# Expert chosen without the exponential, closing turns reordered, last token tiles selected in one pass

### Which function is being tuned?

```python
# x: 6250 x 256; 100000 edges (src, dst), sorted by dst; 8 experts, hidden 1024
def gnn(feat, W1, W2, b, src, dst):
    t1 = feat @ W1
    msg = t1[src] + feat[src] * feat[dst] @ W2
    msg = msg / (sqrt(out_deg[src]) * sqrt(out_deg[dst]))[:, None]
    agg = segment_sum(msg, dst)
    embed = leaky_relu(where(in_cnt > 0, t1 + agg, 0) + b, 0.01)
    return embed / max(norm(embed), 1e-12)

def ffn(x, W1, b1, Wg, bg, Wd, bd):
    H = gelu(x @ W1 + b1)                    # exact gelu
    probs = softmax(H @ Wg + bg)
    assign = argmax(probs)                   # one expert a row
    return sum over e of where(assign == e, probs[:, e] * (H @ Wd[e] + bd[e]), 0)

x = x + gnn(layernorm(x), ...)
x = x + ffn(layernorm(x), ...)
```

### What was edited?

1. The expert of a row is chosen from the logits less their maximum (the largest is zero) in place of the exponential. `choose` stands right behind the logits; the reciprocal of the sum and the row number move to `positions`, one turn later. On TensorE `rank` stands ahead of the token transposes.
2. The five turns without edges have an order of their own (`closing` on TensorE, other places on ScalarE and GpSimd): the token transposes stand ahead of `gates_back` and the expert product, the copy of the transposed tokens ahead of the tile's gelu. Token tiles 37 to 41 put their hidden layer into the banks that the edges used.
3. The tiles 41 to 55 are selected by one pass (`select_last`), by expert in order, with the count of tiles that each expert needs; `select` loses its branch for them, and the tail has no selection.

```diff
+TIE = -2.0 ** -25
...
+        def hidden_banks(j):
+            return bkA if (J1 <= j < J0 or late(j) and not other(j)) else bkH
...                                                            # SyncE, fetch
-                sp.wait_ge(sel_ready, j + 1)
+                sp.wait_ge(sel_ready, min(j + 1, J0))
...                                                            # ScalarE, loop
+                if i >= NI and has(t - 1):
+                    tile_xt(t - 1)
                 if j is not None and j > 0:
                     token_gelu(j - 1)
-                if has(t - 1):
+                if i < NI and has(t - 1):
                     tile_xt(t - 1)
                 if has(t + 1):
                     tile_head(t + 1)
+                if i >= NI:
+                    token_copy(j)
...
-                if j is not None:
+                if j is not None and i < NI:
                     token_copy(j)
...                                                            # VectorE
             def choose(t):
-                dve.wait_ge(exp_done, t + 1)
-                dve.reciprocal(xc[t % 4][:, 2 * D:2 * D + 1], esum)
-                dve.tensor_copy(xc[t % 4][:, 2 * D + 1:ROW].bitcast(I32), tid_i[:, t:t + 1])
-                loop_own(dve.scalar_tensor_tensor(key, ex8, 1.0, rank8[:, :], ALU.is_ge, ALU.mult))
+                dve.wait_ge(exp_in, t + 1)
+                loop_own(dve.scalar_tensor_tensor(key, lgd, TIE, rank8[:, :], ALU.is_ge, ALU.mult))
...
             def positions(t):
+                dve.wait_ge(exp_done, t + 1)
+                dve.reciprocal(xc[t % 4][:, 2 * D:2 * D + 1], esum)
+                dve.tensor_copy(xc[t % 4][:, 2 * D + 1:ROW].bitcast(I32), tid_i[:, t:t + 1])
...
+            def select_last():
+                by_k = lambda a: a.unsqueeze(2).to_broadcast([P, NB2, EX])
+                by_e = lambda a: a.unsqueeze(1).to_broadcast([P, NB2, EX])
+                k = iota_f[:, 0:NB2]
+                dve.tensor_scalar(pk, k, float(P), None, ALU.mult)
+                loop_own(dve.tensor_tensor(left8, filled, taken, ALU.subtract))
+                dve.scalar_tensor_tensor(lim8, filled, -float(P), region[:, :], ALU.add, ALU.max)
+                loop_own(dve.tensor_scalar(left8, left8, float(P - 1), None, ALU.add))
+                loop_own(dve.tensor_copy(tiles8_i, left8))
+                loop_own(dve.tensor_scalar(tiles8_i, tiles8_i, 7, None, ALU.arith_shift_right))
+                loop_own(dve.tensor_copy(tiles8, tiles8_i))
+                loop_own(dve.tensor_tensor_scan(upto8, ones[:, 0:EX], tiles8, 0.0, ALU.mult, ALU.add))
+                loop_own(dve.tensor_tensor(from8, upto8, tiles8, ALU.subtract))
+                dve.tensor_tensor(ge1_ke, by_k(k), by_e(upto8), ALU.is_ge)
+                dve.tensor_tensor(ge0_ke, by_k(k), by_e(from8), ALU.is_ge)
...
+                dve.tensor_copy(pairs[:, 0, :], base_k)
+                dve.tensor_copy(pairs[:, 1, :], e_k).then_inc(sel_ready, 1)
...
+                dve.tensor_copy(skip_i[:, :], skip_k)
...                                                            # VectorE, body
-                if j is not None:
+                if j == J0 - 1:
+                    select_last()
+                elif j is not None:
                     select(j)
...
                     take_logits(t - 2)
+                    choose(t - 2)
...
-                if has(t - 2):
-                    choose(t - 2)
...                                                            # VectorE, tail
-            AHEAD = 5
-            for j in range(J0, J0 + AHEAD):
-                select(j)
             for j in range(J0 - 1, NJ):
                 split(j)
-                if J0 + AHEAD <= j + AHEAD + 1 < NJ:
-                    select(j + AHEAD + 1)
...                                                            # TensorE, body
-                if j is not None:
-                    transpose_tok(j)
                 if has(t - 2):
                     rank(t - 2)
                 if j is not None:
+                    transpose_tok(j)
                     hidden2(j)
...                                                            # TensorE, turns 49 to 53
+            def closing(i):
+                t, j = i - LATE, slot_at(i)
+                if has(t):
+                    transpose_fu(t, False)
+                if has(t - 1):
+                    transpose_xn(t - 1)
+                if has(t - 2):
+                    gates(t - 2)
+                if has(t):
+                    embed(t, False)
+                if has(t - 1):
+                    hidden(t - 1)
+                transpose_tok(j)
+                if has(t - 2):
+                    gates_back(t - 2)
+                expert(j - 1)
+                if has(t - 2):
+                    rank(t - 2)
+                hidden2(j)
```

More of the change, by code:

```diff
@@ L69 @@
 J0 = NV - LAG
+J1 = NT - LAG
+NB2 = NJ - J0 + 1
+TIE = -2.0 ** -25
 TS = 3
@@ L253, in build @@
         lg, lgd, ex8, key, place, placed, filled, taken, pend, skey = (cols8[:, q, :] for q in range(10))
-        pick8 = sb("pick8", [P, 3, EX])
-        soh, sbase, first8 = (pick8[:, q, :] for q in range(3))
+        pick8 = sb("pick8", [P, 2, EX])
+        soh, sbase = pick8[:, 0, :], pick8[:, 1, :]
+        last8 = acc1[:, 2048:2048 + 6 * EX].rearrange("p (q e) -> p q e", e=EX)
+        left8, tiles8, upto8, from8, at8, lim8 = (last8[:, q, :] for q in range(6))
+        tiles8_i = acc1[:, 2112:2112 + EX].bitcast(I32)
+        lastk = acc1[:, 2176:2176 + 6 * NB2].rearrange("p (q k) -> p q k", k=NB2)
+        pk, taken_k, base_k, e_k, skip_k, over_k = (lastk[:, q, :] for q in range(6))
+        lastke = acc1[:, 2304:2304 + 7 * NB2 * EX].rearrange("p (q k e) -> p q k e", q=7, e=EX)
+        at_ke, tb_ke, ge1_ke, ge0_ke, oh_ke, m1_ke, m2_ke = (lastke[:, q, :, :] for q in range(7))
         oneh_h = sb("oneh_h", [P, EX], BF16)
-        cols1 = sb("cols1", [P, 13])
+        cols1 = sb("cols1", [P, 11])
         lmax, esum, kmax, pos, valid, outside, pmax, smax = (cols1[:, q:q + 1] for q in range(8))
         sel_f = cols1[:, 8:10]
-        row_no, before, skip = (cols1[:, q:q + 1] for q in range(10, 13))
+        row_no = cols1[:, 10:11]
         idx_i = sb("idx_i", [P, 2], I32)
         sel_i = sb("sel_i", [P, 2 * NJ], I32)
-        skip_i = sb("skip_i", [P, NJ - J0 + 1], I32)
-        ids_i = sb("ids_i", [P, NJ - J0 + 1], I32)
+        skip_i = sb("skip_i", [P, NB2], I32)
+        ids_i = sb("ids_i", [P, NB2], I32)
         hf_main, hf_other = acc0[:, 0:KH * P], acc0[:, 1280:1280 + KH * P]
@@ L580, in _ @@
                 j = slot_at(i)
+                if i >= NI and has(i - 5):
+                    scatter_tok(i - 5)
                 if j is not None and j >= 2:
@@ L584, in _ @@
                     segment(i, 2)
-                if has(i - 5):
+                if i < NI and has(i - 5):
                     scatter_tok(i - 5)
@@ L704, in token_gelu @@
             def token_gelu(j):
-                banks, out_t = (bkA, hf_other) if other(j) else (bkH, hf_main)
+                banks, out_t = hidden_banks(j), hf_other if other(j) else hf_main
                 for b in (0, 1):
@@ L985, in select @@
                 loop_own(dve.tensor_scalar(soh, rank8[:, :], smax, None, ALU.is_equal))
[L986 to L999, removed]
+                loop_own(dve.tensor_tensor(sbase, soh, taken, ALU.mult))
+                dve.tensor_reduce(sel_f[:, 0:1], sbase, AX.X, ALU.add)
                 dve.tensor_scalar(sel_f[:, 1:2], smax, -1.0, float(EX), ALU.mult, ALU.add)
@@ L1002, in select @@
                 dve.tensor_copy(sel_i[:, 2 * j:2 * j + 2], sel_f).then_inc(sel_ready, 1)
+            def select_last():
[13 more added lines that the diff above has]
+                dve.tensor_tensor(ge0_ke, by_k(k), by_e(from8), ALU.is_ge)
+                loop_own(dve.scalar_tensor_tensor(at8, from8, -float(P), taken, ALU.mult, ALU.add))
+                loop_own(dve.tensor_tensor(at_ke, by_k(pk), by_e(at8), ALU.add))
+                dve.tensor_tensor(oh_ke, ge0_ke, ge1_ke, ALU.subtract)
+                loop_own(dve.tensor_tensor(tb_ke, at_ke, by_e(lim8), ALU.min))
+                dve.tensor_tensor(m2_ke, oh_ke, tb_ke, ALU.mult)
+                dve.tensor_reduce(e_k, ge1_ke, AX.X, ALU.add)
+                loop_own(dve.tensor_tensor(m1_ke, oh_ke, at_ke, ALU.mult))
+                dve.tensor_reduce(base_k, m2_ke, AX.X, ALU.add)
+                dve.tensor_scalar(e_k, e_k, float(EX - 1), None, ALU.min)
+                loop_own(dve.tensor_reduce(taken_k, m1_ke, AX.X, ALU.add))
+                pairs = sel_i[:, 2 * (J0 - 1):2 * NJ].rearrange("p (k a) -> p a k", a=2)
+                dve.tensor_copy(pairs[:, 0, :], base_k)
+                dve.tensor_copy(pairs[:, 1, :], e_k).then_inc(sel_ready, 1)
+                dve.tensor_scalar(over_k, k, upto8[:, EX - 1:EX], None, ALU.is_ge)
+                loop_own(dve.tensor_tensor(taken_k, base_k, taken_k, ALU.subtract))
```

(32 more changed lines are left out.)

### What does the profiler show before the change?

One profiled execution on the slowest core, in us unless ns is written; L12 is line 12 of the kernel. 1 busy time (PEld: TensorE's weight loads), 2 busy tenths in 40 slices (PEclk: granted clock), 3 DMA queues, 4 the chain that ended last, 5 costly groups with the idle time before them and its releaser, 6 DMA issues. The chain is left out here.

```text
span 1481.7 us, 36955 instructions
## 1 busy us (share of the span) xinstructions
PE 1010.3 (68%) x13197; PEld 900.3 (61%) x13197; DVE 922.0 (62%) x3239; ACT 812.1 (55%) x1863; POOL 914.3 (62%) x941
## 2 busy tenths in 40 slices
PE   6941355363558778686777877868677787865886
PEld 6941344352447667576666766767666676764775
DVE  9993365555556565665656656566565666556893
ACT  5881124456656655565556565555555555563543
POOL 6236775666677777777777777777777777211121
PEclk9999967666678897898988889888898888888898
DMA  7137753333344444544544445444544545311320
GB/s 228 42 119 233 230 174 95 96 102 96 100 129 135 129 146 129 144 132 135 148 122 144 134 139 147 123 146 126 146 142 124 145 128 145 82 46 57 87 82 3
DMA packets 102009, 185.60 MB, mean 125 GB/s; under 512 B 20890, under 2 KB 63477, under 8 KB 101829
## 3 DMA queue, kind: packets, MB, share of 16 engines
q0 software_dynamic: 44240, 122.07, 27.9%
q1 hardware_dynamic: 57588, 61.16, 13.9%
HBM read 155.37 MB, written 28.76 MB: 124 GB/s over the span
## 5 line engine op out<-in xcount | busy, mean ns | idle before, releaser
L536 POOL DMA_INDIRECT arena<-g_scratch,src_idx x784 | 757.6, 966 | 248.8 <-issue 234.3
L1222 PE MATMUL bkA<-tile_bufs,arena 128*128 128x64 f16 x3136 | 142.4, 204 | 201.0 <-DMA arena<-g_scratch,src_idx 188.7
L1222 PEld LDWEIGHTS bkA<-tile_bufs,arena 128*128 128x128 f16 x3136 | 125.5, 107 | 225.3 <-DMA arena<-g_scratch,src_idx 163.4
L893 DVE TENSOR_TENSOR accT<-bkA,accT 128x128 f32 x196 | 57.1, 291 | 288.5 <-PE bkA L1225 275.2
L656 ACT ACTIVATE arena<-bkH,b_sb,inv 128x128 f32<-128x128 f32 x392 | 142.5, 470 | 142.4 <-PE bkH L1285 142.3
L1321 PE MATMUL bkH<-arena 128*128 128x128 f16 x2352 | 217.2, 279 | 0.7 <-ACT arena L700 0.7
L711 ACT ACTIVATE accT<-bkH,b_sb,inv 128x128 f32<-128x128 f32 x392 | 146.0, 460 | 125.1 <-PE bkH L1321 125.1
L1321 PEld LDWEIGHTS bkH<-arena 128*128 128x128 f16 x2352 | 208.8, 130 | 0.9 <-ACT arena L700 0.9
L1335 PE MATMUL bkT<-big,arena 128*128 x1176 | 142.4, 279 | 24.5 <-DVE arena L1014 23.5
L1285 PEld LDWEIGHTS bkH<-arena 128*128 128x128 f16 x2352 | 135.9, 98 | 9.1 <-ACT arena L674 1.6
L1335 PEld LDWEIGHTS bkT<-big,arena 128*128 128x128 f16 x1176 | 113.3, 100 | 46.3 <-issue 30.4
(11 more groups left out here) (236 smaller groups left out, 1877.7 us busy)
## 6 DMA issues: line engine op xcount, KB each, us to landing
arena<-g_scratch,src_idx POOLq DMA_INDIRECT x784
accT<-tok_scratch SPq DMA_DIRECT2D x42, 257.0 KB
big<-wd SPq DMA_DIRECT2D x16, 512.0 KB
big<-x SPq DMA_DIRECT2D x6, 1024.0 KB, 10.2
xin<-x SPq DMA_DIRECT2D x48, 128.0 KB
tile_bufs<-x SPq DMA_DIRECT2D x48, 128.0 KB, 3.9
dstf<-bd SPq DMA_DIRECT2D x42, 128.0 KB
arena<-tok_scratch SPq DMA_DIRECT2D x14, 257.0 KB, 2.6
```

Source lines behind the costliest of these rows:

```text
L536: pool.indirect_dma_start(rows_h[:, s, j * 2 * D:(j + 1) * 2 * D], None, g_dram[:, :], bass.IndirectOffsetOnAxis(index, 0)).then_inc(done, 16)
L1222: mm(segp[s % 2][:, h, :], rows_h[:, s, at:at + P], woh[:, s % 2, j, :], start=j + a == 0, stop=j + a == ET)
```

### What were the times without the change?

| what | us |
|---|---|
| median of 3 runs (1484.27 to 1525.79) | 1487.03 |
| the profiled execution, its time | 1483.47 |
| its span | 1481.7 |
| PE busy | 1010.3 (68%) |
| DVE busy | 922.0 (62%) |
| ACT busy | 812.1 (55%) |
| POOL busy | 914.3 (62%) |
| POOL, 784 gathers (L536): busy, idle before | 757.6, 248.8 (234.3 of it "issue") |
| granted TensorE clock, mean | 0.849 |

### What was predicted before the run?

GpSimd's gathers were taken to bound most of the run, except the early turns and the end. Gains of 25 + 4 + 14 = 43 us took 1487 to 1444 us, range 1426 to 1464.

### What happened to the run time?

The edit saved 2.4% of the run time.

The changed kernel takes 1451.88 us in the median (1450.25 to 1488.01) against 1489.62 us for the kernel before; the ratio is 0.9755, with a 95% interval of 0.9711 to 0.9798.

What follows compares the result with a forecast made beforehand.

Steps and rivals of the forecast that it cites:

- Early turns: Early turns: exponential leaves the path of TensorE's and GpSimd's waits; about 3.5 of some 4.7 us a turn back, 25 us.
- Steady turns: Most of the run: GpSimd bounds it with sixteen gathers a turn, nothing shortens a gather; forecast gain 0.
- Closing turns: Closing turns: the choice no longer blocks, but token transposes ahead of the expert product wait for fetched rows; 4 us net gain.
- Tail: From the first late hidden layer: no selection left in the steps, 13 x 1.08 us, 14 us gain.
- The way to slower that was named: Early waits stay, five closing turns stand 4 us longer each, wide selection delays first late fetch: 1500 us; over 2% slower 0.02.

### Why was the prediction right, and which of its terms were not?

- **The main cause.** The kernel is faster by 33 us in the traces because the expert choice no longer waits for the exponential, and because the last fifteen token tiles are selected in one pass. With the choice alone the kernel took 0.9811 of the time before, and the stages of its trace are 24.4 us shorter; with the one pass alone it took 0.9853, and 20.8 us are gone from tile 41 to the end; with both, and the closing turns left as they were, it took 1438.67 us. The reordered closing turns work against it: with them, the kernel takes 1450.25 us or more, and they put 12.2 us back. The forecast of 1444 us was 8 us too low. That it came so near is in part luck: of its terms, one gain was 15.1 us too large and a loss of 9.0 us was taken for a gain of 4, while two gains were 10.8 and 6.9 us too small, so that the errors in good part cancelled.
- **Early turns, forecast 25 us, measured 9.9.** The mechanism was right, the size was not. TensorE does wait for the choice (67.3 us in the six turns from tile 1 to 7), and the wait goes. But the forecast took GpSimd's waits for positions (33.0 us over seven turns, some 4.7 us a turn), kept 3.5 us of each as gain and left the rest to ScalarE's norms and weight pieces. That step was mis-sized: these waits fell only to 24.2 us over seven turns, and a turn fell from 25.6 to 24.1 us. What remains is the hand-over between ScalarE and VectorE, norms and weight pieces in turn, with the windows of the next segment behind them in VectorE's list. With the weight passes of both engines cut to almost nothing a turn took 21.6 us, and from the second turn on GpSimd stood only 0.30 us ahead of a scatter; that the norms hold a part of it is read from the timeline and was not tried. The total wait of an engine told how long it stood, not how much of that could be had.
- **Steady turns, forecast 0, measured 10.8.** The forecast said that nothing shortens a turn bound by GpSimd. Over 36 turns the time fell from 838.7 to 827.8 us, 0.3 us a turn; with the choice alone it was 828.1, without it 838.7 and 842.8. All four kernels with the early choice took 827.8 to 830.3 us here. So the gain is the first part's, and GpSimd was not quite the limit in every turn: over all 36 turns it stood 20.2 us ahead of its token scatters before and 15.7 after. The other 6 us lie in the gathers and the idle time between them, and their cause is open (below).
- **Closing turns, forecast 4 us faster, measured 9.0 slower.** The wait for the fetched rows was foreseen, but as smaller than the gain from an early choice. The early choice alone, with the old order, does give 4.0 us here, and 3.2 with the one pass beside it. The new order takes 12.2 back: TensorE's list puts a product that waits on a memory fetch ahead of `gates_back`, which the choice needs, the expert product and the ranking, and TensorE stands 23.0 us there over the five turns, against 1.8 in the old order. By the lists, fetch, choice, position and the next selection then follow one another where they overlapped before. ScalarE shows the same: the gelu of the last node tile but one starts at 1294.63, behind the token copy, though its hidden layer ended near 1292.5 (1289.16 + 3.36). The Trainium skill, PSUM — Partial Sum Buffer, "Engine vs sequencer instructions", states that the queues of ScalarE, VectorE and GpSimd are strict first in, first out; the trace agrees with these 2.1 us.
- **Tail, forecast 14 us, measured 20.9.** The steps came near the forecast: 73.1 us for 13, against 85.9, which is 12.7. But the mean of 6.6 us a step that the forecast used hid two things: seven steps with a selection had taken 6.55 to 6.71 us and give 8.0 us together, and the first one, still behind the early selections, had taken 11.77 and gives 4.7. What was left out is ahead of them: five selections of 3.3 us each stood between tile 41 and its split, and TensorE waited 5.54 and 2.62 us for the first two late fetches. In one pass all places are known at once, and the first late hidden layer follows after 3.75 us, not 12.02.
- The way to slower that was named, closing turns stretched by the fetched tile, is real: it measured 12.2 us, not 20, and the other two parts outweigh it. Its other two steps were that the early waits stay, which half of TensorE's and 24.2 of GpSimd's 33.0 us did, and that the wide selection delays the first late fetch, which it did not.

### What carries over to other kernels?

A wait that tops the list is worth only what the next limit leaves: look which instruction comes second in the same list, and take the gain from the turn time that it allows (here 67.3 us of waits went and 9.1 us came off the six turns). Where each engine follows a fixed list, put the instruction that waits on a memory fetch as late as its result allows, behind all that other engines wait for; here the other way cost 12.2 us. A chain of tiny dependent selections, one per tile, is best done for all tiles at once as soon as its inputs are final; here that gave 20.8 us.

### What did the runs show of the hardware that was not expected?

The steady turns gained although GpSimd's instructions were not changed. GpSimd over thirty of them (count, busy us, mean ns, idle before), before from 520.5 to 1219 us:

```profile
L536 POOL DMA_INDIRECT arena<-g_scratch,src_idx x480 | 463.6, 966 | 148.7 <-issue 143.8 <-DVE accT L1028 3.7 <-PE bkA L1225 0.9
L566 POOL DMA_INDIRECT tok_scratch<-tile_bufs,idx_i x30 | 31.9, 1064 | 15.4 <-issue 9.3 <-DVE idx_i L978 6.1
```

After, from 510.1 to 1197.9 us:

```profile
L549 POOL DMA_INDIRECT arena<-g_scratch,src_idx x480 | 460.0, 958 | 146.8 <-issue 138.9 <-DVE accT L1071 3.7 <-DVE idx_i L998 2.4
L579 POOL DMA_INDIRECT tok_scratch<-tile_bufs,idx_i x30 | 31.7, 1056 | 10.2 <-issue 8.8 <-DVE idx_i L998 1.4
```

The idle time ahead of the scatters fell by 5.2 us, the busy time of the gathers by 3.6 us and their idle time by 1.9 us. The first of these goes with the early choice: it was 15.4 and 20.8 us in the two kernels without it (before, one pass alone) and 8.9 to 10.2 us in the four with it. The second does not: the mean gather took 966 and 962 ns without the early choice, and 958, 959, 962 and 964 ns with it. So it is not shown that the change makes a gather shorter, and what sets its time was not tried.

Width costs VectorE little: an operation over 128x120 in the one pass took 0.27 to 0.32 us, one over 128x8 took 0.16 to 0.17 us. The whole pass for fifteen tiles took 5.7 us (1334.72 to 1340.39), a single late selection 3.3 us.

The change of function to the exponential cost 1.28 us of table load, and the exponential started 0.02 us behind it (load at 397.26, function at 398.56 us in the kernel before); the function ahead of it had ended 0.01 us before the load. The Trainium skill, ScalarE: Activation LUTs, "What ACT_TABLE_LOAD costs", gives the load as about 1283 ns, which agrees, and adds a drain of about 1380 ns, which this trace does not show.
